# Cross attention: the second round of scores behind the third key tile in every unit

**Profiler page.** How to read it: one execution, slowest core, us unless ns; L and a number is a source line. 1 busy time by engine, 2 the same in 40 slices (tenths; PEclk the granted TensorE clock), 3 DMA queues, 4 the chain that set the end, 5 groups by cost and what they waited for, 6 DMA issues and landing times. The chain is left out here.

```text
span 2097.4 us, 48323 instructions
## 1 busy us (share of the span) xinstructions
PE 1989.0 (95%) x19784; PEld 1614.7 (77%) x19784; DVE 1043.0 (50%) x2397; ACT 877.4 (42%) x1553; POOL 785.6 (37%) x595
## 2 busy tenths in 40 slices
PE   6999999999999999999999999999996577799999
PEld 6778888887888888888888887888884246588887
DVE  3354536455545544464645455554544674554433
ACT  4253553536252626354453526362634415233322
POOL 3443444254344525443444344344520022132321
PEclk9999999999999999999999999999998785899999
DMA  4155557474756475565657474746553100123211
GB/s 163 35 184 185 187 154 232 135 224 149 233 150 213 159 215 164 170 190 180 203 152 232 140 223 155 233 151 207 161 156 138 57 2 2 60 91 106 81 68 43
DMA packets 208005, 313.57 MB, mean 150 GB/s; under 512 B 62413, under 2 KB 161161, under 8 KB 205481
## 3 DMA queue, kind: packets, MB, share of 16 engines
q1 hardware_dynamic: 206536, 308.35, 46.9%
q10 hardware_dynamic: 1248, 2.14, 0.3%
HBM read 201.73 MB, written 108.69 MB: 148 GB/s over the span
## 5 line engine op out<-in xcount | busy, mean ns | idle before, releaser
L511 ACT ACTIVATE b_kT<-b_kv,b_kbw,b_wqk 128x384 f32<-128x384 f32 (+2 forms) x320 | 198.0, 619 | 833.4 <-PE b_kv L918 830.2
L916 PE MATMUL b_kv<-b_hi,w_hi 128*128 128x384 f32 (+2 forms) x1280 | 417.1, 326 | 16.8 <-DVE w_lo L760 15.6
L918 PE MATMUL b_kv<-b_hi,w_lo 128*128 128x384 f32 (+2 forms) x1280 | 400.8, 313 | 0.0
L917 PE MATMUL b_kv<-b_lo,w_hi 128*128 128x384 f32 (+2 forms) x1280 | 399.9, 312 | 0.0
L650 DVE COPY b_V<-b_kv 128x512 f32<-128x512 f32 (+1 forms) x208 | 143.7, 691 | 449.7 <-PE b_kv L937 449.7
L935 PE MATMUL b_kv<-w_hi,b_hi 128*128 128x512 f32 (+1 forms) x832 | 342.0, 411 | 0.0
L937 PE MATMUL b_kv<-w_hi,b_lo 128*128 128x512 f32 (+1 forms) x832 | 328.0, 394 | 0.0
L936 PE MATMUL b_kv<-w_lo,b_hi 128*128 128x512 f32 (+1 forms) x832 | 327.9, 394 | 0.0
L711 DVE CUSTOM_DVE_ANT_0 b_S<-b_s,b_rb 128x384 f32<-128x384 f32 (+1 forms) x600 | 259.5, 485 | 119.7 <-PE b_o L1068 67.3
L446 POOL TENSOR_TENSOR b_ssum<-b_sq 128x384 f32<-128x384 f32 (+2 forms) x80 | 70.5, 881 | 601.5 <-ACT b_sq L517 601.5
L916 PEld LDWEIGHTS b_kv<-b_hi,w_hi 128*128 128x128 f32 x1280 | 242.1, 189 | 66.6 <-issue 57.0
(11 more groups left out here) (202 smaller groups left out, 2755.4 us busy)
## 6 DMA issues: line engine op xcount, KB each, us to landing
b_S<-p_spill SPq DMA_DIRECT2D x750, 128.0 KB, 3.1
p_spill<-b_S SPq DMA_DIRECT2D x180, 512.0 KB, 3.3
b_raw<-in_ctx_txt SPq DMA_DIRECT2D x48, 768.0 KB, 5.1
f_wraw<-in_w_up_gate SPq DMA_DIRECT2D x32, 512.0 KB, 3.5
b_raw<-in_ctx_img SPq DMA_DIRECT2D x16, 516.0 KB, 5.2
b_spare<-in_q_w SPq DMA_DIRECT2D x7, 1024.0 KB, 7.8
b_raw<-in_ctx_txt SPq DMA_DIRECT2D x16, 384.0 KB, 4.4
p_spill<-b_S SPq DMA_DIRECT2D x15, 384.0 KB, 6.1
```

The costliest lines, as they stand in the source:

```text
L511: nc.scalar.activation(kT[:, oc, 0:n], k_ps[:, 0:n], ACT.Identity, bias=kbw[:, v, oc:oc + 1], scale=wqk[:, v, oc:oc + 1]).then_inc(k_done, 1)
L916: pe.matmul(out, w_hi[:, w, c, o], h[:, c, :], start=c == 0, stop=False)
L917: pe.matmul(out, w_hi[:, w, c, o], l[:, c, :], start=False, stop=False)
L918: last = pe.matmul(out, w_lo[:, w, c, o], h[:, c, :], start=False, stop=c == C - 1)
```

**Timings so far.**

- Median of the timed runs: 2101.17 us
- Profiled execution, time / span: 2099.44 us / 2097.4 us
- TensorE matmuls (PE), busy: 1989.0 us, 95%
- VectorE (DVE), busy: 1043.0 us, 50%
- ScalarE (ACT), busy: 877.4 us, 42%
- GpSimd (POOL), busy: 785.6 us, 37%
- First 1575 us of the span: PE busy, granted clock: 1547.08 us, 1.00

**Computes.**

```python
x = x + xattn(layernorm(x), ctx_2048, ...)

def xattn(x, context, ...):                      # 16 heads of 32
    ctx_img, ctx_txt = context[:, :257], context[:, 257:]
    q = rms_norm(linear(x, q_w, q_b), norm_q_w)
    k = rms_norm(linear(ctx_txt, k_w, k_b), norm_k_w)
    v = linear(ctx_txt, v_w, v_b)
    k_img = rms_norm(linear(ctx_img, k_img_w, k_img_b), norm_k_img_w)
    v_img = linear(ctx_img, v_img_w, v_img_b)
    out = softmax(q k^T / sqrt(32)) v + softmax(q k_img^T / sqrt(32)) v_img   # per head
    return linear(out, o_w, o_b)
```

**Change tried.** The condition that places round 1 of the scores, and the weighing that follows it, is now `oc == 2` in every unit. Before, it was `oc == 2` in unit 0 and `oc == 1` in units 1 to 4. Only the order of TensorE's program changes.

```diff
@@ -1136,7 +1136,7 @@
                                 weigh(b - 1, t)
                         for oc in range(C):
                             keys(b, bb, u, slot, oc)
-                            if oc == (1 if u else 2):
+                            if oc == 2:
                                 previous(b, bb, u, 1)
                                 if b:
                                     for t in WEIGHED[u][1]:
```

**Estimate beforehand.** TensorE was taken to set the time in the cross attention, hardly waiting there. Savings of 5.1 us from the image unit over 16 batches and 1 us from other waits led to 2095.3 us, range 2091 to 2100.5.

**Outcome.** About level: a run takes 0.38% less time than it did.

With the change the kernel takes 2089.99 us (median of 20 runs, 2084.75 to 2101.93), the kernel before 2100.11 us (median of 20 runs, 2090.56 to 2109.51). The ratio is 0.9962, with a 95% interval of 0.9944 to 0.9980, so the change saves about 8 us (4 to 12).

A forecast was written before the change was run, and what follows sets the result against it.

The forecast's parts named there:

- TensorE's wait for the key norms in the image unit: Cross attention: TensorE's one repeated wait, at the sums of squared keys, 10.6 us in 32 places; followed in the image unit.
- nothing for units 1 to 3: In units 1 to 3 the later scores still end well before anything asks for them, so no gain was counted.
- The chain: Image unit: third key tile copied earlier, text maxima at about 986.95, ScalarE's negation at about 987.05, 0.4 us earlier.
- The limit of the gain: Image unit: GpSimd's last addition stood idle only 0.32 us, so TensorE gains 0.32 us, 5.1 us over 16 batches.
- One small term: The earlier end of the exponentials may shorten some of the remaining waits, put at 1 us.
- The strongest way to the other side: Image unit: scores reach VectorE 0.5 us later than reckoned, wait grows some 0.2 us a batch, 2104 us; slower: 0.04.

**Why the prediction was right in direction and in cause, and small in size.**

**The main cause of the gain is that TensorE's wait for the key norms in the image unit is gone.** The prediction named it, and it holds. By the starts of the norms the wait itself is worth 3.8 us, about half of the gain of 8 us; most of the rest comes with TensorE's clock, which the prediction left out. The total of the waits at that line fell from 10.6 us in 32 places to 5.8 us in 18. With the order changed in the image unit alone the kernel took 2090.32 us against 2101.37 us, and with it changed in units 1 to 3 alone 2100.08 us, with the wait untouched. The forecast had counted nothing for units 1 to 3, and the ratio of 0.9996 (0.9982 to 1.0011) agrees.

**The chain was read rightly.** The forecast was that the maxima of the text, which had lain ready for 2 us, would come one key tile later and still let ScalarE negate them earlier, since ScalarE's copy of the third key tile (key tile 2) would no longer hold it up. On the time scale of the trace before, the negation was forecast for 987.05 us and came at 986.96. ScalarE's fixed order was the obstacle: with TensorE's program as before, and only ScalarE's negation and exponential put ahead of that copy, the kernel took 2091.08 us against 2101.37 us, the same gain. The Trainium skill, in "PSUM — Partial Sum Buffer", section "Engine vs sequencer instructions", says that the queues of ScalarE, VectorE and GpSimd are strictly first in, first out. The trace before agrees: the negation starts at 987.45 us though its input ended at 985.49.

**The limit of the gain was read rightly, and its size was a little too large.** The negation gained 0.49 us, but GpSimd had only 0.32 us of idle time before its last addition, and the forecast stopped there: 0.32 us a batch, 5.1 us in all. The recorded waits fell by 4.8 us. The starts, which are read more safely, gained 3.8 us. In one image unit they gained 0.26 us and not 0.32, since GpSimd's two additions took 1.56 us in one stretch and 0.75 and 0.74 us apart. And the first of the sixteen batches gained nothing (its wait was 1.12 us before and 1.14 after): GpSimd had no idle time between these additions there even before the change.

**One small term was wrong.** The forecast added 1 us for other waits that an earlier end of the exponentials would shorten. They did not move: the wait in unit 1 was 0.28 us in the trace before and 0.27 us after. These sixteen, and those of the first and the last image unit (1.14 and 0.30 us), are the 18 waits that are left.

**The strongest way to the other side did not come, but it exists.** The forecast named one way in which the kernel could get slower: the maxima, now last to arrive, come too late. They came at 986.93 us against a forecast of 986.95. With this round of the scores put one key tile further back in the image unit, behind key tile 3, it is real: the waits rose to 26.8 us and the kernel took 2135.97 us.

**The sum was too small because it counted these waits alone and held TensorE's clock constant.** The prediction said that the change can gain from TensorE's waits alone. The forecast was 2095.3 us from a median of 2101.17 us, so 5.9 us less. The measured ratio gives 8.0 us less from the same start, 2093.2 us; the median measured later, 2089.99 us, lies 1 us below the range of 2091 to 2100.5. At equal clock the difference is near the forecast: below a mean granted clock of 0.971 the change took 2097.43 us against 2103.48 us, at and above it 2089.26 us against 2093.59 us, so 6.1 and 4.3 us. The groups are small and the clock varies inside them: the same differences are 7.4 and 2.6 us with the order changed in the image unit alone, and 7.5 and 5.3 us with the exponential earlier. The rest is that executions at the higher clock, which are some 8 to 10 us shorter, became more common: 6 of 12 with the change and 5 of 29 before, in one comparison. A share greater by a third, times 8 us, is about 3 us, an estimate. That the share rose is shown in every kernel that has this wait removed and no work added (27 of 51 executions against 13 of 112 with the wait as it was). What brings it about stays open: the same kernel with 20 matmuls added near the end of the cross attention had it in 3 of 24, and the kernel before with 20 matmuls left out there in 1 of 24. All profiled executions had a mean clock below 0.971, so no trace shows the higher clock itself. An estimate says where most of it must be gained. A mean clock of 0.974 in place of 0.967 is 0.007 x 2097 = 15 us of full clock. In the trace before, 3.45 us of full clock are missing in the first 1575 us and some 65 us behind them (the share missing in each 5 us stretch, added up), so at least 11 of the 15 us belong behind the cross attention.

**What to carry to other kernels.**

When an engine that works strictly in order holds up a chain, look for an input that lies ready long before its instruction: delaying that input costs nothing as long as it is there when the engine gets to it, and whatever stood ahead of it may move forward. Follow the chain to the next engine and cap the gain at the idle time that stands there, here 0.32 us on GpSimd. And check both sides of such a place: one key tile later saved 8 us, two key tiles later cost 34.6. And when a gain comes out at twice its sum, compare the executions at equal clock before you look for a second cause in the program: here the wait by itself gave about half.

**What the runs showed of the hardware that was not expected.**

TensorE's clock can fall to half for several microseconds behind a wait of little more than one. With round 1 of the scores behind key tile 3 in the image unit, a wait of 1.29 us was followed by a granted clock of 0.50, and the kernel lost 34.6 us where the waits grew by only 16.2 us. The wait is not enough alone: behind the waits of three other batches, 1.29 us too, and behind that of the first one, 2.33 us, the clock stayed at 1.00. Nor is it shown to be the cause, as the same edit also moves small matmuls to a place shortly ahead of it. The kernel before has single falls of this kind in the same place, though TensorE's recorded wait there is only 0.32 us, in two of its first fifteen batches. These are the 5 us stretches around its image unit whose norms start at 794.87 us (columns as above):

```profile
790.00:795.00 5.00, 4.68 (x29) 3.80 (x27) 0.41 (x1) 4.62 (x8) 4.50 (x3) 1.00 0.16 31
795.00:800.00 5.00, 5.00 (x64) 4.30 (x65) 0.71 (x4) 5.00 (x9) 1.78 (x3) 0.83 0.31 127
800.00:805.00 5.00, 5.00 (x35) 3.84 (x35) 2.89 (x12) 3.14 (x6) 0.00 (x0) 0.82 0.09 22
805.00:810.00 5.00, 5.00 (x42) 4.36 (x41) 2.23 (x4) 4.85 (x7) 1.01 (x1) 1.00 0.05 16
```

That fall cost (0.17 + 0.18) x 5 = 1.75 us of full-speed work, 1.6 us by the starts of the norms. It comes right behind the norms, where small matmuls follow one another. The same happens with the change, once in those batches. Over the first fifteen batches of all profiled executions there are six such falls behind 60 image units in kernels with the wait as it was, and four behind 90 in kernels without it, too few to say that the wait brings them. This is the fall with the change:

```profile
600.00:605.00 5.00, 5.00 (x59) 4.10 (x58) 0.41 (x3) 5.00 (x8) 1.78 (x3) 0.69 0.28 116
```

The Trainium skill, in "TensorE: Matmul & The Clock Gate", section "What's actually happening", describes a gate that sets the clock to full or half by how busy TensorE has lately been. The fall to 0.50 right behind the 1.29 us wait agrees with it; behind the wait of 2.33 us no fall is seen, so the wait alone doesn't decide.

The mean clock also sorts the executions of one kernel: with the change, 11 of 20 had 0.971 and more and a median of 2087.7 us, the other 9 a median of 2096.2 us. That difference within one kernel is as large as the effect of this change, so a median of three executions can miss or double it.
